# Two graph layers in one kernel: the maximum over partitions on TensorE and VectorE, six output groups and the mean at other places between the layers

**Profile.** The page is one execution under the profiler, slowest core; times in us unless marked ns, Lnnn a source line. Parts: engine busy times, 40 slices in busy tenths (PEclk is TensorE's granted clock), DMA queues, the critical chain, the costliest instruction groups (busy, mean ns, idle before and its releaser), DMA issues.

```text
span 4221.3 us, 110421 instructions
## 1 busy us (share of the span) xinstructions
PE 4080.1 (97%) x48140; PEld 1497.8 (35%) x48140; DVE 3375.1 (80%) x3684; ACT 2548.0 (60%) x4285; POOL 1939.1 (46%) x1105
## 2 busy tenths in 40 slices
PE   6999999999999999999999998899999999999998
PEld 2334334334334333333333333333333333333332
DVE  7776776786786786786786786989898988989898
ACT  6887887887887887787787786332323232222310
POOL 1787787686687687686687686000000000000000
PEclk8999999999999999999999999999999999999999
DMA  8012022022022022022022031312112120202021
GB/s 284 19 34 59 22 64 59 22 64 59 16 70 59 11 75 59 3 83 59 2 84 59 2 87 44 109 48 65 56 46 81 26 86 21 81 21 81 21 69 23
DMA packets 261457, 235.75 MB, mean 56 GB/s; under 512 B 141808, under 2 KB 230256, under 8 KB 254832
## 3 DMA queue, kind: packets, MB, share of 16 engines
q1 hardware_dynamic: 260976, 228.70, 18.7%
HBM read 140.31 MB, written 38.01 MB: 42 GB/s over the span
## 4 chain that ended last, share of the span: by engine, by line
PE 68%; DVE 20%; ACT 7%; issue 3%; POOL 1%; SPq 0%; DMA 0%; DVEq 0%; POOLq 0%
PE s_bank L878 24%; PE s_bank L937 15%; PE s_bank L1662 14%; DVE s_stacks L1481 9%; PE s_bank L1666 7%; DVE s_tiles L669 5%; PE s_bank L947 4%; ACT s_tiles L472 3%; PE s_bank L1606 2%; ACT s_part L496 2%; PE s_bank L1630 1%; DVE s_stats L1452 1%; DVE s_part L682 1%; PE s_bank L870 1%; DVE s_stats L630 1%
## 5 line engine op out<-in xcount | busy, mean ns | idle before, releaser
L389 POOL TENSOR_TENSOR s_tiles<-s_tiles 128x1024 f32<-128x1024 f32 x512 | 1221.7, 2386 | 681.8 <-PE s_bank L947 506.1
L1481 DVE SCALAR_TENSOR_TENSOR s_stacks<-s_tiles,s_wv,s_limit 128x2048 f32<-128x2048 f32 x512 | 1184.8, 2345 | 125.2 <-PE s_bank L1666 121.7
L472 ACT ACTIVATE s_tiles<-s_tiles 128x1024 f32<-128x1024 f32 x1024 | 1057.3, 1055 | 292.2 <-DVE s_tiles L669 278.3
L669 DVE SCALAR_TENSOR_TENSOR s_tiles<-s_bank,s_limit 128x1024 f32<-128x1024 f32 x1024 | 1201.5, 1215 | 28.7 <-PE s_bank L878 27.8
L878 PE MATMUL s_bank<-s_stacks 128*32 128x512 f16 x16384 | 987.6, 380 | 22.6 <-DVE s_tiles L669 17.1
L937 PE MATMUL s_bank<-s_tiles,s_v 128*32 128x512 f32 x8192 | 973.5, 593 | 27.9 <-DVE s_part L682 21.0
L1662 PE MATMUL s_bank<-s_stacks,s_v 128*32 128x512 f32 x8192 | 978.0, 595 | 19.5 <-DVE s_stacks L1481 19.5
L878 PEld LDWEIGHTS s_bank<-s_stacks 128*32 128x32 f16 x16384 | 445.6, 97 | 600.8 <-issue 144.6
L682 DVE TENSOR_TENSOR s_part<-s_bank,s_part 128x512 f32<-128x512 f32 x448 | 308.9, 690 | 400.5 <-ACT s_part L496 398.9
L496 ACT ACTIVATE s_part<-s_bank 64x512 f32<-64x512 f32 x1024 | 606.5, 592 | 32.2 <-POOL s_ctxT L397 12.0
L1303 POOL PARTITION_ALL_REDUCE s_top<-s_dmax x7 | 2.8, 398 | 1334.2 <-DVE s_dmax L1470 1164.3
(11 more groups left out here) (122 smaller groups left out, 2515.2 us busy)
## 6 DMA issues: line engine op xcount, KB each, us to landing
s_stacks<-s_stacks SPq DMA_DIRECT2D x256, 128.0 KB, 2.3
s_tiles<-s_rows SPq DMA_DIRECT2D x32, 1024.0 KB, 6.7
s_h<-x SPq DMA_DIRECT2D x32, 512.0 KB, 5.8
s_h<-x SPq DMA_DIRECT2D x8, 2048.0 KB, 9.4
s_o<-x SPq DMA_DIRECT2D x8, 2048.0 KB, 8.9
s_o<-x SPq DMA_DIRECT2D x32, 512.0 KB, 4.3
out<-s_o SPq DMA_DIRECT2D x32, 512.0 KB, 3.8
a_xr<-x SPq DMA_DIRECT2D x56, 256.0 KB, 3.1
```

The costliest lines, as they stand in the source:

```text
L389: nc.gpsimd.tensor_tensor(both[:, ch % 2, :, :], e[:, s, :, :], e[:, s + 1, :, :], ALU.add).then_inc(both_ready, 1)
L472: nc.scalar.activation(tile, tile, ACT.Exp, scale=float(D) ** -0.5).then_inc(p_ready, 1)
L669: nc.vector.scalar_tensor_tensor(e[:, slot(at), :, :], sc[:, 2 * (jt % 2):2 * (jt % 2) + 2, :], -EDGE, spread(limit[:, jt % NT, ib * IW:(i ...
L1481: nc.vector.scalar_tensor_tensor(p[:, jt % PB, :], r[:, n, :], q[:, n, jt:jt + 1], mask[:, jt, :], ALU.max, ALU.mult).then_inc(p_ready, 1)
```

**Timings so far.**

| | before |
|---|---|
| median of 3 executions | 4223.49 us (4221.73 to 4223.79) |
| the profiled execution's own time | 4223.35 us |
| its span | 4221.3 us |
| mean granted TensorE clock | 0.994 of full |
| busy: TensorE matmul | 4080.1 us (97%) |
| busy: VectorE | 3375.1 us (80%) |
| busy: ScalarE | 2548.0 us (60%) |
| busy: GpSimd | 1939.1 us (46%) |
| chain that ended last | PE 68%; DVE 20%; ACT 7%; issue 3%; POOL 1% |

**Task.**

```python
# layer 0: attention with 4 heads of 64, masked by adj, then output projection and layer norm
h = maximum(layernorm(x), 0)
q, k, v = h @ Wq.T + bq, h @ Wk.T + bk, h @ Wv.T + bv        # split in 4 heads
scores = clip(q . k / 8, -10, 10); scores = where(adj == 0, -10, scores)
ctx = softmax(scores) @ v
out = ctx @ Wo.T + bo + h
x = x + layernorm(out) * gamma + beta
# layer 1: additive attention, 4 heads of 64, ALPHA = 0.2
h = maximum(layernorm(x), 0)
q = h @ W;  e = q @ a[:64] (per row) + q @ a[64:] (per column)
e = where(e >= 0, e, 0.2 * e); e = where(adj > 0, e, -9e15)
x = x + elu(softmax(e) @ q)
```

**Modification.**

- The maximum over partitions, a GpSimd partition_all_reduce behind chunk 26, becomes a TensorE transpose to 4 x 128, a reduce_max and a diagonal on VectorE, and four small TensorE matmuls with ones that spread it over the partitions.
- Six of the eight last output groups (EARLY = 6) are projected behind chunks 24 to 29 through pj, and VectorE adds them and takes their statistics there. Two are left behind the last chunk.
- The sum of h for the mean is taken by ScalarE's accumulating copy of the transposed h (which VectorE copied before); the two VectorE sums over 2048 columns go. The matmuls of the mean go behind step 1 of layer 1, and its 16 small ScalarE copies behind the last normalisation.
- ScalarE takes the last rstd after two make_u (before: three), and the normalisation after all four as before. VectorE's last_gain goes behind steps 2, 4, ..., 16 (before: 2 to 9).

```diff
@@ -62,6 +62,8 @@
         self.rstd_x, self.shift_x = sb("s_rstd_x", [P, nt], F32), sb("s_shift_x", [P, nt], F32)
         self.r_c, self.g, self.q_next, self.q = [
             self.wv[:, 0, k * 4 * nt:(k + 1) * 4 * nt].rearrange("p (h t) -> p h t", h=4) for k in range(4)]
+        self.h_part = self.wqk[:, 3 * f + 232:3 * f + 240].rearrange("p (a b) -> p a b", a=kt)
+        self.peak, self.diagonal = self.wqk[0:4, 3 * f + 240:3 * f + 241], self.wqk[0:4, 3 * f + 244:3 * f + 248]
         self.sd = self.wv[:, 1, 0:8 * nt].rearrange("p (t h) -> p t h", t=nt)
         self.s_rows = self.wv[0:4 * nt, 1, 8 * nt:]
         self.dmax, self.top = sb("s_dmax", [P, 4], F32), sb("s_top", [P, 4], F32)
...
@@ -263,6 +267,7 @@
     j_pj = j_tr(B - 1, False) + G_TR
     j_tail = j_pj + NT
     PJ, PEAK, SCALE, ROWS = 2 * NCH, 3 * NCH, 3 * NCH + 2, 3 * NCH + 5
+    EARLY = G_WO * (IB - 1) // IB
     def tail_bank(k):
         return (den, pj)[k % 2]
@@ -365,7 +370,6 @@
             batch(b, False, True)
         batch(B - 1, False, False)
         sp.wait_ge(behind_free, j_tail + 1)
-        sp.wait_ge(s.h_summed, KT)
         sp.dma_start(last_x, rows_of(x, B - 1)).then_inc(last_x_in, 16)
         sp.wait_ge(s.prep_free, s.G_PREP)
         sp.dma_start(s_dram, s.s_rows[:]).then_inc(s.s_out, 16)
@@ -427,10 +431,6 @@
             k = (ch % C_B - POST - 1) // 2
             if b and (ch % C_B - POST) % 2 and 0 <= k < G_WO:
                 add_beta(b, k)
-            if pr == 1 and b == B - 1 and c == PEAK + 2:
-                pool.wait_ge(s.dmax_ready, 1)
-                pool.sem_inc(waited, 1)
-                nc.gpsimd.partition_all_reduce(s.top[:], s.dmax[:], P, RMAX).then_inc(s.top_ready, 1)
             if pr == 1 and 20 <= c < 20 + G_WO:
                 add_bias(b, c - 20)
         for ch in range(CHUNKS - 4, CHUNKS):
@@ -536,17 +536,13 @@
                 make_o(2 * k)
                 make_o(2 * k + 1)
-        def move_mean():
-
-            act.wait_ge(s.mean_made, 1)
-            for quarter in range(4):
-                for c in range(4):
-                    last = nc.scalar.activation(s.mean_next[c * DH:(c + 1) * DH, :, quarter],
-                                                pj[quarter * DH:(quarter + 1) * DH, 0:PAIRS], ACT.Copy, scale=1.0 / N)
-            last.then_inc(s.mean_moved, 1)
-
         def second_layer(c):
+            if c // NCH == 1:
+                k = c % NCH
+                act.wait_ge(behind_ready, j_tr(B - 1, False) + k + 1)
+                nc.scalar.activation(hT[:, k % KT, (k // KT) * IW:(k // KT + 1) * IW], pj[:], ACT.Copy,
+                                     accum_out=s.h_part[:, k % KT, k // KT:k // KT + 1]).then_inc(behind_free, 1)
             if c == SCALE + 1:
                 act.wait_ge(s.tops_scaled, 1)
                 for hd in range(4):
@@ -603,8 +599,6 @@
             turn_mask(NT - G_QK + g)
         for ch in range(CHUNKS + 3):
             step(ch)
-        move_mean()
-
         def last_rstd():
             make_rstd(2 * B, rstd_o)
@@ -740,7 +734,7 @@
             if ib == 2 and (pr == 0 or nxt):
                 dve.wait_ge(hi_ready, (2 * b + pr + 1) * G_QK + k + 1)
                 low_half(k, 1 - pr, pj[:]).then_inc(behind_free, 1)
-            if pr == 1 and ib == 1:
+            if pr == 1 and ib == 1 and nxt:
                 dve.wait_ge(behind_ready, j_tr(b, first) + k + 1)
                 move_hT(k, pj[:]).then_inc(behind_free, 1)
             if pr == 1 and ib == 3 and nxt:
@@ -765,23 +759,40 @@
             dve.wait_ge(s.wa_step, 2 * n + 1)
             nc.vector.reduce_sum(wx[:, kt, F + half * 4:F + half * 4 + 4], wa, axis=AX_X).then_inc(s.wa_step, 1)
+        def ahead(c):
+
+            if c // NCH == PJ // NCH:
+                move_pj(2 * (c - PJ))
+            if c == PEAK + 1:
+                dve.wait_ge(s.peak_turned, 1)
+                nc.vector.reduce_max(s.peak, pj[0:4, 0:P], axis=AX_X).then_inc(s.peak_taken, 1)
+                dve.wait_ge(s.peak_taken, 1)
+                nc.vector.tensor_scalar(s.diagonal, ident[0:4, 0:4], s.peak, None, ALU.mult).then_inc(s.diagonal_ready, 1)
+            if c == SCALE:
+                dve.wait_ge(s.top_spread, 1)
+                nc.vector.tensor_copy(s.top[:], pj[:, 0:4])
+                nc.vector.tensor_scalar(s.top_g[:], pj[:, 0:4], -ALPHA, None, ALU.mult)
+                nc.vector.tensor_scalar(s.top_q[:], pj[:, 0:4], ALPHA - 1.0, None, ALU.mult).then_inc(s.tops_scaled, 1)
+
         def second_layer(c):
             if NCH <= c - 4 < NCH + 4:
                 extend_w(c - NCH - 4)
             if c // NCH == PJ // NCH:
                 move_pj(2 * (c - PJ) + 1)
+            if c == PJ:
+                dve.wait_ge(behind_free, j_pj + 1)
+                nc.vector.reduce_sum(s.h_sum[:], s.h_part, axis=AX_X).then_inc(s.h_summed, KT)
             if c == PEAK:
                 dve.wait_ge(behind_free, j_tail + 1)
                 nc.vector.reduce_max(s.dmax[:], s.sd[:, :, 4:].rearrange("p t h -> p h t"),
                                      axis=AX_X).then_inc(s.dmax_ready, 1)
-            if c in (PEAK, PEAK + 1):
-                kt = c - PEAK
-                nc.vector.reduce_sum(s.h_sum[:, kt:kt + 1], hT[:, kt, :], axis=AX_X).then_inc(s.h_summed, 1)
-            if c == SCALE:
-                dve.wait_ge(s.top_ready, 1)
-                nc.vector.tensor_scalar(s.top_g[:], s.top[:], -ALPHA, None, ALU.mult)
-                nc.vector.tensor_scalar(s.top_q[:], s.top[:], ALPHA - 1.0, None, ALU.mult).then_inc(s.tops_scaled, 1)
+            g = c - PEAK
+            if 0 <= g < EARLY:
+                dve.wait_ge(bias_added, G_WO * (B - 1) + g + 1)
+                add_context(g, j_tail + g)
+            if 0 < g <= EARLY:
+                stats_of_o(g - 1, j_tail + g - 1)
         def post_behind(ch):
@@ -800,8 +811,8 @@
                 c = ch % C_PR
                 for i in range(JC):
                     clip(JC * ch + i, c // NCH, (JC * c + i) % NT)
-            if ch - 2 >= CHUNKS - C_PR and (ch - 2) % C_PR // NCH == PJ // NCH and ch - 2 < CHUNKS:
-                move_pj(2 * ((ch - 2) % C_PR - PJ))
+            if CHUNKS - C_PR <= ch - 2 < CHUNKS:
+                ahead((ch - 2) % C_PR)
             if 3 <= ch < CHUNKS + 3:
                 post_behind(ch - 3)
                 normalise(ch - 3)
@@ -839,9 +850,9 @@
         for ch in range(CHUNKS + 3):
             step(ch)
         dve.wait_ge(bias_added, G_WO * B)
-        for g in range(G_WO):
+        for g in range(EARLY, G_WO):
             add_context(g, j_tail + g, tail_bank(g))
-            if g:
+            if g > EARLY:
                 stats_of_o(g - 1, j_tail + g - 1)
         stats_of_o(G_WO - 1, j_tail + G_WO - 1)
         aggregate(2 * B)
@@ -957,31 +968,49 @@
                 last = by_columns(pj[:, 0:FX], hT[:, kt, t * P:(t + 1) * P], wx[:, kt, :], kt == 0, kt == KT - 1)
             last.then_inc(behind_ready, 1)
-        def second_layer(c):
+        def wait_context(b, ib):
+
+            pe.wait_ge(*added(b * C_B + C_PR + (ib + 1) * NCH - 1))
+
+        def ahead(c):
             if c // NCH == PJ // NCH:
-                project_second(2 * (c - PJ) + 1)
+                project_second(2 * (c - PJ))
+            if c == PEAK + 1:
+                pe.wait_ge(behind_free, j_tail + 2)
+                pe.wait_ge(s.dmax_ready, 1)
+                pe.sem_inc(waited, 1)
+                nc.tensor.transpose(pj[0:4, 0:P], s.dmax[:], ident[:]).then_inc(s.peak_turned, 1)
+            if c == SCALE:
+                pe.wait_ge(behind_free, j_tail + 3)
+                pe.wait_ge(s.diagonal_ready, 1)
+                pe.sem_inc(waited, 1)
+                for k in range(4):
+                    last = nc.tensor.matmul(pj[k * DH:(k + 1) * DH, 0:4], ones[0:4, :], s.diagonal, start=True, stop=True)
+                last.then_inc(s.top_spread, 1)
             if c == ROWS:
-                pe.wait_ge(behind_free, j_tail + 1)
+                pe.wait_ge(behind_free, j_tail + 6)
                 pe.wait_ge(s.r_ready, 1)
                 pe.sem_inc(waited, 1)
                 nc.tensor.transpose(pj[0:4 * NT, 0:P], s.r_c[:].rearrange("p h t -> p (h t)"),
                                     ident[:]).then_inc(s.prep_ready, s.G_PREP)
-        def make_mean():
-
-            pe.wait_ge(s.h_summed, KT)
-            pe.wait_ge(s.prep_free, s.G_PREP)
-            pe.sem_inc(waited, 1)
-            for pr in range(PAIRS):
-                for kt in range(KT):
-                    last = nc.tensor.matmul(pj[:, pr:pr + 1], wx[:, kt, pr * P:(pr + 1) * P], s.h_sum[:, kt:kt + 1],
-                                            start=(kt == 0), stop=(kt == KT - 1))
-            last.then_inc(s.mean_made, 1)
-
-        def wait_context(b, ib):
-
-            pe.wait_ge(*added(b * C_B + C_PR + (ib + 1) * NCH - 1))
+        def second_layer(c):
+
+            if c // NCH == PJ // NCH:
+                project_second(2 * (c - PJ) + 1)
+            g = c - PEAK
```

(67 more changed lines are left out.)

**After the run.** Change in run time: -0.23%.

| | median | runs | ratio to before, 95% interval |
|---|---|---|---|
| before | 4222.73 us | 14 | |
| changed | 4213.32 us | 14 | 0.9977 (0.9970 to 0.9984) |

The change saves 9.4 us of the medians (4222.73 - 4213.32), 0.23%. The profiled execution of the changed kernel took 4213.07 us.

What follows compares the result with a forecast made beforehand. TensorE was taken to bound layer 0, though it idles around the change; 5.0 us before the last chunk's end plus 9.9 behind it minus 3.0 in layer 1 saves 11.9, giving 4211.6 us, likely between 4206 and 4216.5.

Steps and rivals of the forecast that it cites:

- Main cause: Before L947, layer 0: GpSimd's maximum holds its queue, the tile sum comes late, and TensorE idles 13.2 us.
- The time to the end of the last chunk: Up to the last chunk's end: 17.0 us go, six groups add 10.5 and waits 1.5, so 5.0 us earlier.
- 1.5 us of new waits: In the chunks: short shared-bank waits, for scaled maxima before group 2 and copied rows before group 5, 1.5 us.
- The stretch behind the last chunk: From the last chunk's end to layer 1's first matmul: 12.7 us remain of 22.6, so 9.9 less.
- the two remaining groups: Behind the last chunk: the two output groups left there take 3.5 us.
- The statistics and the first tile of weights: Before layer 1's first matmul: statistics and aggregation take 3.0 us, the first tile of weights 2.4.
- the 3.8 us for the last context add: Behind the last chunk: GpSimd's last context add remains, about 3.8 us.
- VectorE's wait in layer 1: At step 2 of layer 1: VectorE waits for a group ScalarE normalises only after four make_u, 3 us lost.
- The other side: In the one bank: six handovers each wait some 3.5 us, 21 us, time about 4231 us; no separate chance given.
- The sum: Over all stretches: 5.0 + 9.9 - 3.0 = 11.9 us saved, giving 4211.6 us.

**Why the prediction was right, and which of its terms were off.**

**Main cause: right.** The prediction said that GpSimd's maximum over partitions held up its queue, so that TensorE idled 13.2 us for a tile sum. This is what the change gained by. The changed kernel with only the maximum back on GpSimd took 4225.0 us, no faster than before (ratio 1.0005, 0.9996 to 1.0015), and the kernel before with only the maximum moved took 4210.0 us, 13.0 us less. In the kernel before the reduction itself lasted 0.39 us; GpSimd stood 6.1 us before it and 9.4 us before the next add, with a MODIFY_POOL_CONFIG at the head of each gap:

```profile
L433 POOLq MODIFY_POOL_CONFIG  x2: 23/23/23, 2592.6 to 2592.6; - x2
...
L403 POOLq MODIFY_POOL_CONFIG  x2: 83/83/83, 2598.8 to 2598.8; - x2
```

```profile
2598.45 0.39 POOL L433 PARTITION_ALL_REDUCE s_top<-s_dmax  x1 [6.08 <-issue]
2608.20 1.25 POOL L403 TENSOR_TENSOR s_o<-s_o,a_bo 128x512 f32<-128x512 f32 x1 [9.36 <-issue]
```

The Trainium skill ("GPSIMD Engine Reference", section 2.1 Instruction dispatch) says that the first call of freshly loaded code pays about 6 us behind that instruction with nothing visible in the profile; the 6.1 us before the reduction agree, the 9.4 us behind it are longer. The same page of the Trainium skill (section 4.1 Engine selection) gives reductions over partitions to GpSimd. For 128 x 4 values between other GpSimd work the runs went against it: a transpose of 0.27 us and matmuls of 0.24 us, with five small VectorE instructions, were 13.0 us cheaper.

**The time to the end of the last chunk: right.** Forecast was 17.0 us gone (the idle, the half pace behind it, the sums of h), 10.5 us of output groups moved in and 1.5 us of new waits, 5.0 us less. From chunk 24 to the end of the last one it fell from 48.0 to 42.8 us, 5.2 us less. Both halves of this sum hold: with the maximum and the sums of h changed but all eight groups behind the last chunk the stretch took 31.4 us, 16.6 less than before, and the six groups then added 11.4 where 12.0 were forecast. The waits in it were not those that the 1.5 us stood for, though: TensorE waited 3.0 us for the copy of the rows and ran slowly behind it, and the groups made up for that by filling some 3.6 us of waits for VectorE, GpSimd and ScalarE that the kernel without them has there.

**The stretch behind the last chunk: right way, mis-sized.** Forecast was 12.7 us from the end of the last chunk to the first matmul of layer 1, 9.9 less than before; it took 16.2, so 6.4 less. The term that failed is the two remaining groups: 3.5 us was put down, at the pace of seven groups run together, and they took 6.26 us. The statistics and the first tile of weights took 6.05 us instead of 5.4; that is the rest, as the 3.8 us for the last context add came true. TensorE had waited 3.84 us for GpSimd's last context add, and the granted clock of the stretch that holds them says the rest:

```profile
core 0: us, PE busy (x) PEld busy (x) DVE busy (x) ACT busy (x) POOL busy (x), PEclk, DMA share, GB/s
2584.00:2616.00 32.00, 30.73 (x446) 15.48 (x438) 24.42 (x36) 22.20 (x36) 22.53 (x14) 1.00 0.20 65
2616.00:2626.00 10.00, 7.87 (x72) 3.02 (x72) 2.60 (x6) 4.78 (x11) 5.56 (x4) 0.83 0.36 109
2629.00:2642.00 13.00, 6.26 (x64) 3.19 (x64) 6.43 (x25) 9.64 (x39) 10.48 (x10) 0.63 0.98 377
```

1.00 is the full 2.4 GHz; 0.63 is a mean over a stretch that lies mostly at the lower level of 1.2 GHz. It is not the load on the DMA engines (busy share 0.98): in the kernel with eight groups behind the last chunk the same matmuls ran at clock 1.00 and 55 ns each under a DMA share of 1.00. The pace after a pause was in view before: the prediction itself counted 1.8 us for it behind the 13.2 us idle, and left it out behind the pause that the change makes. The Trainium skill ("TensorE: Matmul & The Clock Gate", section What's actually happening) puts it as "the default state is throttled, and activity releases the throttle"; the trace agrees, 98 ns a matmul behind the pause and 55 in an unbroken row of the same matmuls.

**VectorE's wait in layer 1: right size, wrong reason.** Forecast was 3 us lost at step 2, because ScalarE normalises the first group only after four make_u (the copies of one head each, some 4.3 us) in a row, ending 19.5 us after the last chunk. VectorE waited 3.11 us there. But the kernel before normalises behind four make_u as well, and VectorE does not wait in it. What differs is how many of them stand behind last_rstd, which needs VectorE's last statistics: two now, one before. ScalarE in the changed kernel, then in the kernel before:

```profile
2639.43 0.31 ACT L477 ACTIVATE a_rstd_o<-s_mv,s_eps 128x16 f32<-128x16 f32 x1 [3.33 <-DVE s_mv L631]
...
2639.89 3.91 ACT L1421 ACTIVATE s_v<-s_h,s_wv 128x64 f32<-128x64 f32 x16
...
2644.23 3.91 ACT L1421 ACTIVATE s_v<-s_h,s_wv 128x64 f32<-128x64 f32 x16
...
2648.57 2.03 ACT L459 ACTIVATE s_bank<-s_o,a_shift_o,a_rstd_o 128x256 f32<-128x256 f32 x4
```

```profile
2653.28 0.31 ACT L477 ACTIVATE a_rstd_o<-s_mv,s_eps 128x16 f32<-128x16 f32 x1 [2.60 <-DVE s_mv L637]
...
2653.74 3.92 ACT L1385 ACTIVATE s_v<-s_h,s_wv 128x64 f32<-128x64 f32 x16
...
2658.09 2.04 ACT L459 ACTIVATE s_bank<-s_o,a_shift_o,a_rstd_o 128x256 f32<-128x256 f32 x4
```

ScalarE stands 3.33 us for the statistics with two make_u done. From the statistics on it needs 10.2 us to the first normalised group (last_rstd, two make_u of 4.3 us, the group), and VectorE 7.1 us to its step 2; the difference is the wait. With all eight groups behind the last chunk ScalarE stood 8.68 us for the statistics, and VectorE's wait was still 3.18 us. In the changed kernel both moments came some 3.1 us later than forecast (23.7 instead of 20.5 us after the last chunk, and 20.6 instead of 17.5), so their difference came true partly by luck. With last_gain begun at step 4 instead, the wait was gone, the stretch from the first matmul of layer 1 to the first take_num fell from 63.2 to 59.7 us, and the kernel took 4209.9 us. Putting last_rstd back behind three make_u was not tried.

**The other side: did not come.** It was that each of six handovers in the one bank would wait 3.5 us. Only one did: 3.0 us for the copy of the rows. One more waited 0.3 us, for the scaled maxima.

**The sum.** Forecast was 11.9 us saved and 4211.6 us; the medians differ by 9.4 us, and the time was 4213.3 us. The three stretches together save only 8.5 us, 3.4 less than forecast, nearly all of it behind the last chunk. That the total missed by less is luck: what the medians have more lies outside the three stretches.

**What the small total hides.** The change saved 9.4 us where its best part alone saves 13.0. The six output groups moved into the chunks cost some 6 us net: with all eight behind the last chunk the kernel took 4208.0 us, and the two stretches together 52.9 instead of 58.9 us. TensorE is the limit in the chunks, so six groups made that stretch 11.4 us longer, and behind it only 5.3 us were saved. About 4.5 us of the 6 lie in matmuls at slow pace: 1.7 us in the group behind the 3.0 us wait (3.58 instead of 1.9) and 2.8 in the two behind the 3.84 us wait (6.26 instead of 3.5). This part differs from one execution to the next: with the same two waits, the kernel with last_gain from step 4 lost 3.4 us by it (its two groups took 5.09 us), and the one with the maximum on GpSimd again 4.6 us (5.19). The row of eight groups, begun after a wait of 1.43 us, ran at full pace and also covered the wait for GpSimd's last context add. What the sums of h and the mean bring by themselves was not tried alone; between the kernel with the maximum alone and the one with all eight groups behind the last chunk, which differ in them and in the order in layer 1, the first two stretches fall from 57.9 to 52.9 us, and the 3.2 us wait in layer 1 takes most of it back.

**What to carry to other kernels.**

Look at the gaps around a rare GpSimd operation, not at its duration: here 0.39 us of work held a queue on which TensorE depended for over 13 us, and a few tiny instructions on TensorE and VectorE did the same. Moving work ahead of a tail pays only as far as the bounding engine has idle time there: here six groups cost 11.4 us in the chunks and gave back 5.3 behind them. A block of matmuls at the end also hides another engine's latency; cut short, it left a pause of 3.84 us here, after which the rest ran at 98 instead of 55 ns a matmul. When an order is changed, follow what each consumer now waits for on a third engine, and count from the last input that it needs: two make_u behind last_rstd, where one had stood, cost VectorE 3.1 us, which moving its first use back by two steps gave back.

**What was not expected of the hardware.**

The way back from the GpSimd reduction costs as much as the way there (6.03 and 6.08 us) or more: 7.12 us in the changed kernel with the maximum on GpSimd and 9.36 us in the kernel before, until the next tensor_tensor. In layer 1 of the kernel before, where GpSimd has only its seven reductions, the first alone has a MODIFY_POOL_CONFIG (2810.9 us) and starts 6.0 us behind it (2816.9). In the kernel before a load of 2 MB (last_x, issued at 2596.58) ran during the gap behind the reduction at 2598.45, in the other it had been issued earlier (at 2582.94); whether this makes the 2.2 us is not shown, it is one execution of each.
